# A front loop with its input norm one turn ahead, a new order of ScalarE's steps in a turn, and weighed sums by accumulating transposes

## What was changed

Every step but the load, the statistics and the norm of x moves one turn back; that means the norm of tile t0 is made while the rows of tile t0-1 are made. ACT's steps in a turn are in a new order, and ln2 comes ahead of qkv row 2. The weighed sums get `is_transpose=True` and keep their accumulation. Waits are added where the norm could run ahead of its readers. xn now waits for all 8 steps of the norm, not for the first 4. The diff, cut:

```diff
@@ SP
-                        t = t.back(3)
+                        t = t.back(4)
                         if exists(t, BT):
                             sp.wait_ge(after_made, t.n * 2 + 2)
...
-                    turns(sp, BT, 3, turn, 5)
+                    turns(sp, BT, 4, turn, 5)
@@ POOL
                             n = norm[t.odd]
+                            if later(t, 2):
+                                pool.wait_ge(xn1_made, t.n * S - S)
                             hold(pool, x_mv, t.n * S + S, pool_passed)
...
-                        t = t0.back(2)
+                        t = t0.back(3)
...
-                        t = t0.back(1)
+                        t = t0.back(2)
...
-                    turns(pool, BT, 2, turn, 4)
+                    turns(pool, BT, 3, turn, 5)
@@ ACT: xn, attt, ln2t, xn1, xnt, exponential, logits, qkv row 0, after, ln2, qkv row 2
+                        t = t0.back(1)
+                        if exists(t, BT):
+                            act.wait_ge(x_norm, t.n * X_NORM + X_NORM)
+                            if later(t, 2):
+                                act.wait_ge(xn_used, t.n - 1)
+                            for s in range(S):
+                                act.activation(xn[t.odd][:, s], x[t.odd][:, s], ACT.Identity,
...
                         t = t0.back(3)
+                        if exists(t, BT):
+                            if later(t, 1):
+                                act.wait_ge(proj_done, t.n * 2)
+                            for j in range(HALVES):
+                                act.wait_ge(att_turned, t.n * 2 + j + 1)
+                                act.activation(attt[:, j], bank[2 + j][:], ACT.Copy).then_inc(attt_made, 1)
+                        t = t0.back(4)
                         if exists(t, BT):
                             act.wait_ge(ln2_turned, t.n + 1)
...
                                 act.activation(ln2t[:, j], bank[j][:], ACT.Copy).then_inc(ln2t_made, 1)
...
+                        t = t0.back(1)
+                        if exists(t, BT):
                             act.wait_ge(xn_made, t.n * S + S)
                             if later(t, 1):
                                 act.wait_ge(xn_turned, t.n)
                             for s in range(S):
                                 act.activation(xn1[:, s], xn[t.odd][:, s], ACT.Identity, bias=one_col[:, 0:1],
...
                             act.wait_ge(xn_turned, t.n + 1)
...
                                 act.activation(xnt[:, j], bank[j][:], ACT.Copy).then_inc(xnt_made, 1)
-                        t = t0.back(3)
+                        t = t0.back(2)
+                        if exists(t, BT):
+                            act.wait_ge(score_ready, t.n + 1)
...
+                            act.activation(prob[:], shifted[:], ACT.Exp, scale=float(D) ** -0.5).then_inc(exp_done, 1)
+                        t = t0.back(4)
...
-                        t = t0
+                        t = t0.back(1)
...
-                        t = t0.back(2)
+                        t = t0.back(3)
...
-                        if exists(t, BT):
-                            keep_qkv(t, 2)
...
+                        t = t0.back(1)
+                        if exists(t, BT):
+                            keep_qkv(t, 2)
-                    turns(act, BT, 3, turn, 5)
+                    turns(act, BT, 4, turn, 6)
@@ PE: the order of the steps stays, each one turn further back
                                     last = pe.matmul(bank[2 + j][:, s * P:(s + 1) * P], part[:, j * P:(j + 1) * P], ident[:],
-                                                     start=u == 0, stop=u == s)
+                                                     start=u == 0, stop=u == s, is_transpose=True)
...
-                    turns(pe, BT, 3, turn, 5)
+                    turns(pe, BT, 4, turn, 6)
@@ DVE
                     def front_stats(t):
                         dve.wait_ge(x_in[t.odd], t.half * 16 + 16)
+                        if later(t, 2):
+                            dve.wait_ge(x_norm, t.n * X_NORM - X_NORM)
...
                         if exists(t0, BT):
                             front_stats(t0)
...
+                        if exists(t0.back(2), BT):
+                            keep_qkv(t0.back(2), 3)
+                            mha = products(t0.back(2))
+                            scores(t0.back(2), mha)
+                        if exists(t0.back(3), BT):
+                            residual(t0.back(3))
+                        if exists(t0.back(2), BT):
+                            weigh(t0.back(2), mha)
...
+                        t = t0.back(1)
+                        if exists(t, BT):
+                            if later(t, 2):
+                                dve.wait_ge(weighed_made, t.n * 7 - 7)
+                            keep_qkv(t, 1)
-                    turns(dve, BT, 3, turn, 5)
+                    turns(dve, BT, 4, turn, 6)
```

More of the change, by code:

```diff
@@ L537, in turn @@
                                                scale=norm[t.odd][:, 2, s:s + 1]).then_inc(xn1_made, 1)
-                        t = t0.back(1)
+                            act.wait_ge(xn_turned, t.n + 1)
+                            if later(t, 1):
+                                act.wait_ge(qkv_done, t.n * S)
+                            for j in range(HALVES):
+                                act.activation(xnt[:, j], bank[j][:], ACT.Copy).then_inc(xnt_made, 1)
+                        t = t0.back(2)
                         if exists(t, BT):
@@ L738, in turn @@
                             front_stats(t0)
[L739 to L744, removed]
-                        if exists(t0.back(2), BT):
-                            residual(t0.back(2))
-                        if exists(t0.back(1), BT):
-                            weigh(t0.back(1), mha)
-                            assert mha.done == MHA, mha.done
[L750 to L753, removed]
-                    turns(dve, BT, 3, turn, 5)
+                        if exists(t0.back(2), BT):
+                            keep_qkv(t0.back(2), 3)
[5 more added lines that the diff above has]
+                            weigh(t0.back(2), mha)
+                            assert mha.done == MHA, mha.done
+                        t = t0.back(1)
+                        if exists(t, BT):
[3 more added lines that the diff above has]
+                    turns(dve, BT, 4, turn, 6)
         with ExitStack() as own:
```

7 lines of the change are left out of this document (1 added, 6 removed).

## The program it belongs to

```python
xn   = layernorm(x)                              # no weights
ln1  = layernorm(xn) * w + b                     # a second norm, with weights
qkv  = ln1 @ qkv_weight.T                        # 256 -> 384: 16 q heads, 4 k heads, 4 v heads of 16
att  = softmax(causal(q k^T * scale)) v          # over the 4 rows of one position
hidden = xn + att @ proj_weight.T
ln2  = layernorm(hidden)
logits = ln2 @ router_weight.T                   # 256 -> 16 experts
```

## Where the time went without the edit

| what | value |
|---|---|
| runs of the kernel | 2137.54, 2144.31, 2151.80 us, median 2144.31 us |
| span of the profiled execution | 2142.5 us (the only time of that execution that is given) |
| PE busy | 1864.6 us, 87% |
| DVE busy | 1398.3 us, 65% |
| ACT busy | 822.7 us, 38% |
| POOL busy | 911.2 us, 43% |
| front loop, first load of x to last logits | 45.3 to 429.2 us of the span |

### Its profile

How to read it: one execution, slowest core, us unless ns; L and a number is a source line. 1 busy time by engine, 2 the same in 40 slices (tenths; PEclk the granted TensorE clock), 3 DMA queues, 4 the chain that set the end, 5 groups by cost and what they waited for, 6 DMA issues and landing times. The chain is left out here.

```text
span 2142.5 us, 37546 instructions
## 1 busy us (share of the span) xinstructions
PE 1864.6 (87%) x13095; PEld 1661.7 (78%) x13096; DVE 1398.3 (65%) x3479; ACT 822.7 (38%) x1945; POOL 911.2 (43%) x1399
## 2 busy tenths in 40 slices
PE   2688888729899998997899999999787898878998
PEld 1476767628599885997899999999664798855997
DVE  2566666365456554554678878887476688785787
ACT  1455555316333373332233333333254233452332
POOL 4345454216545465452413322331174356570554
PEclk7799999859999999999899999999898999998999
DMA  4243433111301112011344334333243122241122
GB/s 133 103 153 119 152 117 117 59 37 57 118 31 53 60 58 96 28 47 45 126 127 129 119 109 128 119 117 100 78 122 117 30 75 85 89 147 50 50 63 72
DMA packets 152646, 194.77 MB, mean 91 GB/s; under 512 B 19849, under 2 KB 137935, under 8 KB 150430
## 3 DMA queue, kind: packets, MB, share of 16 engines
q1 hardware_dynamic: 109486, 122.16, 18.4%
q0 software_dynamic: 16928, 49.43, 7.3%
q10 hardware_dynamic: 26064, 20.99, 2.9%
HBM read 105.24 MB, written 88.21 MB: 90 GB/s over the span
## 5 line engine op out<-in xcount | busy, mean ns | idle before, releaser
L1719 ACT ACTIVATE hid<-bank 128x512 f32<-128x512 f32 x160 | 95.7, 598 | 330.3 <-PE bank L128 325.5
L126 PE MATMUL bank<-rows_hi,up_hi 128*128 128x256 f32 x640 | 188.5, 295 | 7.0 <-POOL up_lo L1785 7.0
L128 PE MATMUL bank<-rows_hi,up_lo 128*128 128x256 f32 x640 | 181.8, 284 | 0.0
L127 PE MATMUL bank<-rows_lo,up_hi 128*128 128x256 f32 x640 | 181.7, 284 | 0.0
L128 PE MATMUL bank<-down_hi,hid_lo 128*128 128x256 f32 x640 | 181.2, 283 | 0.0
L126 PE MATMUL bank<-down_hi,hid_hi 128*128 128x256 f32 x640 | 181.1, 283 | 0.0
L127 PE MATMUL bank<-down_lo,hid_hi 128*128 128x256 f32 x640 | 181.1, 283 | 0.0
L1822 DVE TENSOR_TENSOR hid_lo<-hid,hid_hi 128x512 fp32r<-128x512 f32 x160 | 140.7, 894 | 54.8 <-ACT hid_hi L1719 53.5
L1109 POOL DMA_INDIRECT buf_d<-lt,to_row x128 | 130.4, 1019 | 79.8 <-issue 24.8
L1423 PE MATMUL bank<-wconv,knt 128*128 128x128 f32 x1280 | 156.4, 278 | 0.0
L1119 POOL DMA_INDIRECT job_picked<-h_d,from_row x128 | 133.4, 1042 | 52.6 <-issue 22.4
(11 more groups left out here) (302 smaller groups left out, 5647.6 us busy)
## 6 DMA issues: line engine op xcount, KB each, us to landing
buf_d<-zeros SPq DMA_DIRECT2D x16, 1280.0 KB, 7.5
rows_in<-buf_d SPq DMA_DIRECT2D x80, 256.0 KB, 3.0
h_d<-h ACTq DMA_DIRECT2D x80, 256.0 KB, 3.5
x<-in_x SPq DMA_DIRECT2D x16, 512.0 KB, 5.1
after_d<-after SPq DMA_DIRECT2D x16, 512.0 KB, 2.9
ln_d<-ln SPq DMA_DIRECT2D x16, 512.0 KB, 3.2
xa<-in_x SPq DMA_DIRECT2D x16, 512.0 KB, 4.2
lt<-ln_d SPq DMA_DIRECT2D x64, 128.0 KB, 2.0
```

The lines of the kernel that those rows point to most:

```text
L126: pe.matmul(dst, hi, mhi, start=start and i == 0, stop=False)
L127: pe.matmul(dst, hi, mlo, start=False, stop=False)
L128: mm = pe.matmul(dst, lo, mhi, start=False, stop=end)
L1719: act.activation(dst[:, 2 * half:2 * half + 2].rearrange("p f c -> p (f c)"), bank[half][:], ACT.Gelu_apprx_tanh).then_inc(e_hid, 1)
```

## A guess before measuring

The prediction took a ring of waits running mostly through PE to bound the 21.53 us turn. A turn of 17.0 us gave 54 us, fill 8 and drain 5, so 67 off 2142.5: a median of 2077, range 2066 to 2106.

## On the chip

New time over old: 0.968, so faster.

| | before | after |
|---|---|---|
| median of the runs, us | 2142.7 (4 runs, 2137.5 to 2151.8) | 2076.65 (4 runs, 2072.4 to 2079.0) |
| span of the profiled execution, us | 2142.5 | 2073.6 |
| ratio, 95% interval | | 0.968, 0.965 to 0.971 |
| mean turn from tile 3's to tile 15's qkv, us | 21.49 | 17.10 |
| last logits of the front loop start at, us | 429.0 | 358.8 |

The forecast was 2077.

A forecast was written before the change was run, and what follows sets the result against it.

The forecast's parts named there:

- Weighed sums: On PE, 20 accumulating transposes in place of 40 instructions: 2.2 us in place of 4.47, 2.27 us off the path.
- ACT's order: From the projection to xn1's transposes, with xn moved off that path: 4.1 us in place of 5.22, 0.6 us idle left.
- ln2 ahead of row 2: From qkv's start to the identity product on PE: about 5.2 us in place of 6.44, a gain of 1.24 us.
- The lag at 0: Statistics and norm of x made a turn ahead on DVE and POOL, with the added waits: costed at 0.
- The turn: One steady turn of the front loop: PE's distances sum to 16.9 us, 17.0 taken, in place of about 21.5.
- Fill: The first tiles, up to tile 3's qkv: 9.8 us less by the terms, 8 counted to allow for a clock drop.
- Drain: From tile 15's qkv to its projection: about 27 us in place of 32.25, so 5 us less.
- Sum: Whole kernel: 54 + 8 + 5 = 67 us off the profiled 2142.5, with the median at 2077.
- the first: Rival: the turn is held elsewhere, by DVE's thin spare time and semaphore handovers, at about 18.2 us; 2092 us, chance 0.15.
- The second: Rival: PE's clock falls once a turn, 1.8 us each time, 23 us back; 2100 us, chance 0.07.
- the fourth: Rival: PE's clock falls in the 3.1 us of transposes and stays at the lower level; 2258 us, chance 0.03.
- The third: Rival: the weighed sums' transposes come as pairs and save nothing on PE, turn 19.2 us; 2106 us, chance 0.05.

The follow-up runs named there:

- e1: The kernel before with is_transpose=True on the weighed sums and nothing else: turn 19.20 us, median 2108.8 us, ratio 0.9838 to before.
- e5: The changed kernel with xn moved from the head of ACT's turn to between attt and ln2t: turn 19.87 us, 2107.6 us in one run.
- e11: The changed kernel, but POOL starts the weighed values only when DVE's three early values are done: turn 16.59 us, median 2064.3 us, ratio 0.9638 to before.
- e3: The changed kernel, but ACT copies qkv row 2 ahead of ln2 as before: turn 17.98 us, median 2082.4 us, ratio 0.9705 to before.
- e4: The changed kernel with statistics and norm of x back in the turn of their rows: turn 23.77 us, 2165.3 us in one run.
- e9: The changed kernel with every weighed sum done four times over, same values: turn 23.77 us, 2176.6 us in one run.

## Looking back

### Why the prediction was right

By its own steps:

- Weighed sums: 2.2 us forecast, 2.18 measured; the lower of the two bounds was the right one, and e1 shows all of it in the turn (21.49 to 19.20).
- ACT's order: 4.1 us from the projection to xn1's transposes, 4.00 measured, with 0.38 of idle left where I said 0.6 (0.5 to 0.7 among the signs). e5 gives xn's place its price: 1.96 us more of PE's wait, and more by the clock.
- ln2 ahead of row 2: 5.2 us forecast, 5.37 to 5.89 measured. PE's own distance is 5.16 (e11), and the rest is the wait for row 1. e3 makes the swap 1.28 us by distances, where the sum had 1.24, and 0.9 of it reach the turn.
- The lag at 0: right as a term, since nothing in the changed kernel waits for the norm of x. The reason given with it, that without the lag every microsecond of POOL's steps would be on the path, is what e4 shows.
- The turn: 16.9 by the sum, 17.0 taken, 17.10 measured. Two errors offset each other here. The steps of PE and ACT were put a little too long, 0.3 us in all: without DVE's lateness the turn is 16.59 (e11). And the step that was too small is DVE's: I gave it 2.7 us from the exponential's end to the last early value; it is 3.6 (144.71 to 148.34) in nine turns of twelve and 3.2 in the other three. The new wait for the exponential was forecast at 1.2 us and is 0.93. That the early values would come to lie beside POOL's was in the rows, since I placed POOL's start at +18.9 and the early values up to +19.6, and I gave the overlap no price. The slack was smaller than I said, too: I let row 1 be 1.1 us late, counted to the start of its copy, but PE waits for the copy's end, 0.56 later, so 0.5 us are free. In the long turns the copy starts 3.88 us behind qkv (148.65 less 144.77), 1.1 later than the 2.78 before, and PE loses 0.7.
- Fill: 8 us forecast, 122.37 less 111.29 = 11.1 measured. Without the allowance of 1.8 for a fall of the clock the terms gave 9.8, and it wasn't needed: tile 2's qkv takes 5.53 us. The other 1.3 lie mostly at tile 1, whose qkv comes at 76.70, 1.8 us early where I had said 0.8. Tiles 2 and 3:

```profile
94.66 5.53 PE L661 MATMUL bank<-wqkv,xnt 128*128 128x384 f32 x16 [1.18 <-ACT xnt L545]
...
111.29 5.54 PE L661 MATMUL bank<-wqkv,xnt 128*128 128x384 f32 x16
```

- Drain: 5 forecast. From tile 15's qkv to its projection are 26.46 us (316.49 to 342.95) in place of 32.25, so 5.8.
- Sum: 67 us forecast. 12 x (21.49 - 17.10) = 52.7, with 11.1 and 5.8 that is 69.6; the span fell by 68.9. The steady part gave 1.3 less than the 54 forecast and the two ends 4 more, so part of the closeness is that they offset. That the median is within 0.4 us of the forecast is luck beyond that: the four runs of the changed kernel lie between 2072.4 and 2079.0, and the part behind the last logits differs by up to 12 us between traces. The medians are 66 us apart.

Of the rivals, the first (the turn held elsewhere, 18.2) has its mechanism in the trace, DVE's row 1, but at less than half of its price: 0.5 us a turn by e11 where it had 1.3. The second and the fourth fall with PEclk 1.00 over 111 to 317 us and with e9. The third falls with 20 instructions in place of 40.

### What to carry to other kernels

Where a ring of waits sets the turn, write it down as distances of starts on the engine it goes through most, and move off it whatever can be made a turn earlier; but move the producer first, since a step at the head of an in-order engine's turn holds all that stands behind it, and a wait of some us can then cost clock on top (e4, e5). When a turn gets shorter, look also at which instructions of DVE and POOL come to lie side by side. A float32 transpose is worth writing as one, accumulating or not: here it halved the instructions and their time.

### What the runs showed of the hardware

- DVE's products of two inputs in SBUF slow down beside POOL's. An early value is 0.42 us alone and 0.86 at the median of the changed kernel, where POOL's weighed values run at the same time; e11, which keeps the two apart, has all 36 at 0.417 to 0.427:

```profile
L731 DVE TENSOR_TENSOR early<-qkv,prob x36: 417/420/427, 113.0 to 296.6; 128x256 f32<-128x256 f32 x36
```

  POOL pays less: in a turn two or three of its seven take 0.79 to 0.83 us, the others 0.64. In three steady turns one of POOL's takes 0.92 to 0.94 and the early value beside it 0.42, so then POOL is the one that is slowed. Statistics of x (1.39 us for four at 149.13, inside POOL's 146.63 to 151.25) and copies from PSUM (0.56) beside POOL's are as fast as without (0.41 us for one of the statistics and 0.56 for a copy either way). The Trainium skill ("GPSIMD Engine Reference", 1. Specifications) says that POOL's interfaces to SBUF are shared with VectorE, with contention for DVE instructions that have two SBUF inputs; the traces agree, with a factor of two for a DVE product that is slowed. What in the chip makes them wait for each other no run here isolates.
- An accumulating float32 transpose of 128x128 is one instruction of 0.109 us, and 80 of them in a row leave the granted clock at 1.00.
- A wait of 5.3 us on PE took the clock to 0.50 before the wait was over (e4), and after one of 2.3 us next to eight transposes it was lower in eight of twelve turns (e5), while 1.6 us in the kernel before never did in its steady turns (PEclk 1.00 from 122 to 380 us). What decides between the last two stays open.
